# Dense products without use among the attention's transposes, and gamma kept out of the deviation

**Profiler page.** The page is one execution under the profiler, slowest core; times in us unless marked ns, Lnnn a source line. Parts: engine busy times, 40 slices in busy tenths (PEclk is TensorE's granted clock), DMA queues, the critical chain, the costliest instruction groups (busy, mean ns, idle before and its releaser), DMA issues.

```text
span 228.3 us, 3753 instructions; the slowest of 8 cores (213.4 to 228.3 us)
## 1 busy us (share of the span) xinstructions
PE 204.6 (90%) x1355; PEld 143.4 (63%) x1355; DVE 112.5 (49%) x284; ACT 100.2 (44%) x293; POOL 88.3 (39%) x170
## 2 busy tenths in 40 slices
PE   0599999999899997999998998988997999999990
PEld 0599989665535535565564555443545988889980
DVE  0239455415632431351355446572379783446745
ACT  2232523455333214323777737553134566656512
POOL 3099500489882800000433323384099960000000
PEclk9999999999955556999975555555899999999998
DMA  5999960000004054000000000000000000000001
GB/s 119 290 224 273 293 254 0 1 4 0 0 3 138 0 210 207 0 3 0 0 0 3 3 0 0 3 0 0 3 0 0 0 0 3 0 1 0 3 1 48
DMA packets 3100, 11.91 MB, mean 52 GB/s; under 512 B 451, under 2 KB 1418, under 8 KB 2826
## 3 DMA queue, kind: packets, MB, share of 16 engines
q1 hardware_dynamic: 2496, 11.33, 16.4%
q10 hardware_dynamic: 586, 0.35, 0.7%
HBM read 11.40 MB, written 0.27 MB: 51 GB/s over the span
## 4 chain that ended last, share of the span: by engine, by line
PE 74%; DVE 11%; ACT 6%; DMA 3%; issue 3%; POOL 2%; SPq 0%; DVEq 0%; ACTq 0%; POOLq 0%
PE PS L700 9%; PE PS L831 8%; PE PS L854 8%; PE PS L755 6%; PE PS L649 5%; PE PS L631 5%; PE PS L401 3%; PE PS L771 3%; DMA haar<-in_haar 3%; PE PS L764 3%; PE PS L371 2%; PE PS L472 2%; ACT probs L1031 2%; PE PS L360 2%; PE PS L532 2%
## 5 line engine op out<-in xcount | busy, mean ns | idle before, releaser
L700 PE MATMUL PS<-early,probs 128*128 128x128 f32 (+1 forms) x108 | 28.3, 397 | 5.5 <-ACT probs L1031 4.6
L1228 POOL TENSOR_TENSOR zfactor<-zfactor,half_power 128x2 f32<-128x2 f32 x18 | 12.4, 691 | 52.8 <-ACT turned L1053 52.7
L700 PEld LDWEIGHTS PS<-early,probs 128*128 128x128 f32 (+1 forms) x108 | 17.4, 200 | 17.4 <-issue 10.2
L1222 DVE TENSOR_REDUCE mx<-PS 128x2 f32<-128x356 f32 x36 | 18.2, 526 | 20.2 <-PE PS L662 11.0
L1041 DVE COPY turned<-PS 128x384 f32<-128x384 f32 (+1 forms) x30 | 16.3, 547 | 18.4 <-PE PS L700 17.7
L1299 DVE TENSOR_TENSOR hid_lo<-hid,hid_hi 128x370 fp32r<-128x370 f32 x24 | 14.8, 625 | 16.6 <-ACT hid L1104 12.9
L1101 ACT ACTIVATE hid_hi<-PS,late 128x370 fp32r<-128x370 f32 x24 | 13.7, 570 | 19.2 <-PE PS L854 19.2
L831 PE MATMUL PS<-hid_hi,w_parts 128*128 128x370 f32 x72 | 20.4, 337 | 0.2 <-DVE hid_lo L1299 0.2
L755 PE MATMUL PS<-turned,va 128*32 128x178 f32 (+1 forms) x192 | 17.5, 472 | 1.2 <-issue 1.2
L649 PE MATMUL PS<-kT,qT 32*64 32x178 f32 x96 | 17.5, 453 | 0.0
L1031 ACT ACTIVATE probs<-PS,zbias,zfactor 128x178 f32<-128x178 f32 x36 | 16.1, 512 | 1.0 <-DVE zbias L1236 1.0
(11 more groups left out here) (226 smaller groups left out, 424.2 us busy)
## 6 DMA issues: line engine op xcount, KB each, us to landing
w<-in_w SPq DMA_DIRECT2D x1, 2304.0 KB, 10.5
w<-in_w SPq DMA_DIRECT2D x1, 1536.0 KB, 23.0
w<-in_w_rest SPq DMA_DIRECT2D x2, 768.0 KB, 14.2
w_qk<-in_w_qk SPq DMA_DIRECT2D x2, 576.0 KB, 16.6
rows<-in_rows SPq DMA_DIRECT2D x1, 768.0 KB, 18.4
w_pw<-in_w_pw SPq DMA_DIRECT2D x1, 720.0 KB, 15.3
pl_cols<-in_pl_cols SPq DMA_DIRECT2D x1, 576.0 KB, 8.7
pg_cols<-in_pg_cols SPq DMA_DIRECT2D x1, 576.0 KB, 10.7
```

The source lines that it names most:

```text
L700: ins = nc.tensor.transpose(PS[:, bank, 128 * c:128 * c + n], probs[0:n, u % PRING].rearrange("p j t -> p (j t)")[:, 128 * c:128 * c + 128 ...
L1222: nc.vector.tensor_reduce(cell_pair(mx, pair, cell), by_two(bank_of(s, pair, cell)), AX.X, ALU.max, negate=True).then_inc(mx_ready, 1)
```

**Timings so far.**

| | us |
|---|---|
| median of three runs (lowest to highest) | 229.05 (228.92 to 229.81) |
| profiled execution, its own time | 230.08 |
| its span on the slowest core | 228.3 |
| spans of the 8 cores | 213.4 to 228.3 |
| busy on the slowest core: TensorE | 204.6 (90%) |
| VectorE | 112.5 (49%) |
| ScalarE | 100.2 (44%) |
| GpSimd | 88.3 (39%) |

**Task.**

```python
# first layer: the diagonal (but for the class token) is masked
attn = jnp.einsum('bihd,bjhd->bhij', q, k) * scale[None, :, None, None]
attn = jnp.where(mask[None, None], -jnp.inf, attn)
attn = jax.nn.softmax(attn, axis=-1)
out = jnp.einsum('bhij,bjhd->bihd', attn, v).reshape(b, n, c)
...
# second layer
def _zscore_last(t, n):
    m = t.mean(axis=-1, keepdims=True)
    var = ((t - m) ** 2).sum(axis=-1, keepdims=True) / (n - 1)
    return (t - m) / (jnp.sqrt(var) + EPS_Z)
logits = jnp.einsum('bqhd,bkhd->bhqk', Q, K) * scale
logits = gamma * _zscore_last(logits, T)
probs = jax.nn.softmax(logits, axis=-1)
attn = jnp.einsum('bhqk,bkhd->bqhd', probs, V).reshape(B, T, D)
```

**Change tried.**

`pe_fill` puts dense products (128x128 by 512 columns, bfloat16, an operand pair that lies in SBUF anyway) into the bank that the next transposed probabilities will take. Nobody reads them; each waits, as the transpose does, until that bank is free, but not for the probabilities. In the first layer the second and later pairs have two such products (one ahead of the first image logits of the next pair, one behind them) and the first pair has six; the last pair has one. In the second layer a pair has six (two at each of three places), the first pair ten, the last two. In all 15 and 36. Beside that, the deviation of the second layer is divided by |gamma| (at least 1e-30): a column `gamma` comes with the constants, VectorE makes the scale once by four operations on 128x1, and GpSimd multiplies by it instead of by the constant.

```diff
+TINY = 1.0e-30
+FILL_FRONT, FILL_STEP = 4, ((1, 1, 0), (2, 2, 2))
...
-        def pe_turn_probs(pe, s, u):
+        def pe_wait_turn_bank(pe, s, u):
 
             banks = T_BANKS[s]
-            bank, n = banks[u % len(banks)], tile_rows(u)
+            bank = banks[u % len(banks)]
             if u >= len(banks):
                 pe_wait_turned(pe, s, u - len(banks))
             elif bank in Q_BANKS[s]:
...
                 pe.wait_ge(v_ready, 1)
+            return bank
+
+        def pe_fill(pe, s, u, n):
+
+            if n and u < NL:
+                pe_keep_clock(pe_wait_turn_bank(pe, s, u), n)
+
+        def pe_turn_probs(pe, s, u):
+
+            bank, n = pe_wait_turn_bank(pe, s, u), tile_rows(u)
...
+                pe_fill(pe, s, TILES * pair, FILL_STEP[s][0] + (0 if pair else FILL_FRONT))
                 if after < PAIRS:
                     pe_image_logits(pe, s, after, 0)
+                    pe_fill(pe, s, TILES * pair, FILL_STEP[s][1])
                 if pair in (2, 4):
                     pe_mix(pe, s, pair // 2 - 1, 0)
                 pe_turn_probs(pe, s, TILES * pair)
                 if after < PAIRS:
                     pe_image_logits(pe, s, after, 1)
                 pe_turn_probs(pe, s, TILES * pair + 1)
+                if after < PAIRS:
+                    pe_fill(pe, s, TILES * pair + 2, FILL_STEP[s][2])
...
-            nc.gpsimd.tensor_scalar(z, z, (T - 1) ** -0.5, EPS / HD ** -0.5, ALU.mult, ALU.add).then_inc(dev_ready, 1)
+            nc.gpsimd.tensor_scalar(z, z, dev_scale[:], EPS / HD ** -0.5, ALU.mult, ALU.add).then_inc(dev_ready, 1)
...
+        def dve_scale_of_deviation(dve, ch):
+
+            dve.wait_ge(ld_late, 16)
+            ch.link(nc.vector.tensor_scalar(dev_scale[:], gamma, -1.0, TINY, ALU.mult, ALU.max))
+            ch.link(nc.vector.tensor_tensor(dev_scale[:], dev_scale[:], gamma, ALU.max))
+            ch.link(nc.vector.reciprocal(dev_scale[:], dev_scale[:]))
+            nc.vector.tensor_scalar(dev_scale[:], dev_scale[:], (T - 1) ** -0.5, None, ALU.mult).then_inc(scale_ready, 1)
...
+            if s == 0:
+                dve_scale_of_deviation(dve, ch)
...
+                pool.wait_ge(scale_ready, 1)
                 for pair in range(PAIRS):
                     for cell in range(CELLS_A_PAIR):
                         pool_deviation(pool, ch, pair, cell)
```

More of the change, by code:

```diff
@@ L85 @@
 LATE = (("spread", 128, (128,)), ("lower", 128, (E * E,)), ("bg", 128, (E,)), ("gate_w", 128, (2, E)),
-        ("b1", 128, (UNITS,)), ("ln1", 128, (2, 2)), ("mean_cols", 128, (3, BC)), ("sum_parts", 2 * E, (E,)), ("b2", 128, (2, E)))
+        ("b1", 128, (UNITS,)), ("ln1", 128, (2, 2)), ("mean_cols", 128, (3, BC)), ("sum_parts", 2 * E, (E,)), ("b2", 128, (2, E)), ("gamma", 128, (1,)))
 TILES, PAIRS = 3, HEADS // 2
@@ L166, in build @@
         ident, heads = _parts(early, EARLY)
-        spread, lower, bg, gate_w, b1, ln1, mean_cols, sum_parts, b2 = _parts(late, LATE)
+        spread, lower, bg, gate_w, b1, ln1, mean_cols, sum_parts, b2, gamma = _parts(late, LATE)
+        dev_scale = sb("dev_scale", [128, 1])
         ident_bf = sb("ident_bf", [128, 128], BF16)
@@ L293, in build @@
             sem(n) for n in "pv_psum o_ready den_psum inv_ready on_ready pr_psum res_ready resb_ready".split())
-        mean_psum, image_psum, xc_ready, squares_ready, dev_ready, zbias_ready = (
-            sem(n) for n in "mean_psum image_psum xc_ready squares_ready dev_ready zbias_ready".split())
+        mean_psum, image_psum, scale_ready, xc_ready, squares_ready, dev_ready, zbias_ready = (
+            sem(n) for n in "mean_psum image_psum scale_ready xc_ready squares_ready dev_ready zbias_ready".split())
         x2_ready, x2T_psum, x2T_ready, x2T_hi_ready, x2T_lo_ready = (
@@ L1681, in _layout @@
     o["lower"] = np.broadcast_to(low.reshape(1, -1), (128, E * E))
+    o["gamma"] = np.full((128, 1), f["L0_ffn_gamma"])
     o["bg"] = np.broadcast_to(f["L0_ffn_bg"][None], (128, E))
```

**After the run.** Run time went down by 4.3%.

The changed kernel takes 222.73 us (median of six, 219.06 to 224.88), the kernel before beside it 229.44 us (228.92 to 229.99). The ratio is 0.957, with a 95% interval of 0.948 to 0.966; it is not the quotient of those two medians (0.971), as it leaves out the executions that count as slow (one die slower than the other, or over 1.5% above the fastest of the kernel), which for the change are the three of 224.68 to 224.88 us, the profiled one among them. The profiled execution of the change took 224.88 us, with 223.1 us on its slowest core. In the three executions that the ratio uses, the slowest core had 217.3 to 218.9 us; in the profile core 2 (219.4 us) comes nearest to that.

What follows compares the result with a forecast made beforehand. TensorE was taken as the limit where the change acts, because its clock falls. The terms -11.2 - 9 + 1.5 + 2.5 gave about -16 us, so 213 us, between 205 and 230 us.

Steps and rivals of the forecast that it cites:

- What bounds the attention layers: In both attention layers TensorE limits because its granted clock falls; in the second it is busy 41.84 of 45 us.
- The first layer: First layer: clock kept gains 9.7 us plus about 1.5 us (11.2); 15 dense products charged 1.5 us of their 3.4.
- The second layer: Second layer: with the clock kept 45 us become 36, gaining 9 us; 36 dense products are charged 2.5 us.
- The strongest way to the other side: Clock holds in first layer, falls in second; 36 products cost 16 us; about 233 us; chance of slower overall 0.19.
- The scale by gamma: Second layer's deviation scale: adds four tiny VectorE operations, once, off the path; no time was charged.

**Why the prediction was right in direction and too large in size.**

The forecast was 213 us, between 205 and 230, with a chance of 0.76 for faster; measured were 222.73 us, 6.7 us less than the 229.44 of the kernel before, where 16 were forecast.

**What bounds the attention layers: right.** The prediction held that TensorE bounds them because its granted clock falls to the lower of its two levels, and that dense products would keep it up. With the earlier waits and the scale by gamma but no product, the kernel took 229.87 us, ratio 1.0004 (0.997 to 1.004). With the same 51 products on 32 by 32 cells of the array in place of 128 by 128 it took 250.42 us, and the clock fell in both layers. So the gain comes from dense products, and not from the earlier waits, from the scale or from a TensorE that is only busier. The Trainium skill, page "TensorE: Matmul & The Clock Gate", section "HAM oscillation — how this bites in real kernels", tells of a kernel whose clock falls again and again because TensorE pauses between its groups of products. By that rule the thin products, with which TensorE pauses less than with the dense ones, would have kept the clock at least as well. The trace does not agree, and the measurement decides: with the thin products TensorE was busy for all of 8 us and the clock fell right behind them, and from 60 to 90 us it was busy 30.00 of 30 us at a granted clock of 0.50; with the dense ones it was busy 27.68 of 30 us at 1.00.

**The first layer: right, a little too large.** The prediction priced the fall at 11.2 us from two cores of one execution (9.7 up to the first denominators, and 1.5 by estimate for the output products behind), and charged 1.5 us for 15 products. Measured from the first image queries to the end of the layer: 49.8 us on the slowest core before, 41.3 us after, where a core that kept the clock without products had 39.3. So the fall cost 10.5 us, the products cost 2.0 us of their 3.4, and the net is 8.5 us against the 9.7 forecast. The clock kept in the first layer is the main cause of the measured outcome: with the first layer's products alone the kernel took 220.46 us, ratio 0.959 (0.957 to 0.961), and the whole change has 0.957 (0.948 to 0.966).

**The second layer: here the sum failed.** The prediction counted 9 us for the clock kept, less 2.5 us for 36 products, on the slowest core. That size is about right on the cores that did keep the clock: 56.2 us for the layer, against 61.6 and 63.9 us before, so 5.4 to 7.7 us net against 6.5. No run kept the clock there without products, so the 9 and the 2.5 us are borne out by their difference only. What was wrong is that every core would keep it. With six products per pair, four of the eight cores of the profile fell for a part of the layer, and these are the four with a mean clock below 0.98. Over all six executions 23 of 48 cores were below 0.98; where those of the other five fell, their means do not say. The slowest core of the profile fell for 34 us and took 68.1 us for the layer, 4.3 us more than the slowest before, as each product costs 0.425 us at the lower level and lies on the path there. Another fell for 26 us and took 64.2 us. The time is that of the slowest of 8 cores, so one such core is enough, and every execution had one with a mean clock of 0.949 or less. With the second layer's products alone the kernel took 228.55 us, about what it took before (229.92). With nine per pair in place of six no core of the profile fell in the layers, and the kernel took 215.47 us, ratio 0.938 (0.934 to 0.942). So of the 9.7 us by which the forecast was too low, 7.3 are by that run the second layer's falls. On the slowest core the first layer's 1.2 us too much account for part of the rest; the remainder was not broken down. The direction was right by the first layer alone, while the sum counted on both.

**The strongest way to the other side: the right mechanism, priced too high.** It was a clock kept in the first layer and lost in the second, at 233 us. That is what the slowest core of the profiled execution did, at 223.1 us (224.88 us for the kernel). The forecast charged 16 us for 36 products at 0.45 us with 3 us absorbed, so 13; the layer grew by 4.3 us against the slowest core before, and by 6.4 us against 61.7 us on a core that fell there without products. Fourteen of the 36 ran at the full clock ahead of the fall, and the fall was shorter, 34 us in place of about 44.

**The scale by gamma** was put off the path. With the scale and the earlier waits but no product the kernel took 229.87 us against 229.92, so neither shows in the time, unless one had made up for the other.

**What to carry to other kernels.**

Where TensorE is busy at the lower clock, compare the cores of one execution stage by stage: one that kept the clock shows what the fall costs. Products without use pay in a stage only if the clock then holds there on every core, because where it falls they cost twice as much on the engine that sets the pace; so look at all cores and all executions, and not at the mean, before such a count is settled. Products over the whole array did it here, and products that only fill time made it slower.

**What the runs showed of the hardware beyond what was expected.**

- With thin products TensorE was busy without a pause (4.00 of 4 us in two stretches running), and the granted clock still fell, from 1.00 to 0.51, in the stretch behind them. In the first layer the falls came at about 55 to 58 us on all eight cores, and in the kernel before, which has no new product, at 60 to 70 us on seven.
- The same program on eight cores, in one execution, held the clock on some and lost it on others: 209.1 us at 0.992 and 223.1 us at 0.918 with the change. What decides it from core to core was not settled; with nine dense products per pair in place of six, all 32 cores of four executions had 0.990 or more.
- A short fall takes most of the gain. With six products per pair the second layer took 56.2 us with no fall, 60.6 us with one of 11 us, 64.2 us with two of 26 us together, and 68.1 us with one of 34 us. Without products there it took 61.7 us, although the clock was down for 38 us.
- A clock kept gives less than the halved time of TensorE says: in the second layer its busy 28.5 us of 30 at 0.50 became 26.2 of 30 at 1.00 with 36 products and 27.3 of 30 with 52, and the layer went from 61.7 us to 56.2 and 57.3 us.
